# Attention weights split and node sums added on VectorE and ScalarE, and loads reordered around the edge stage

**Trace summary.** How to read it: one execution, slowest core, us unless ns; L and a number is a source line. 1 busy time by engine, 2 the same in 40 slices (tenths; PEclk the granted TensorE clock), 3 DMA queues, 4 the chain that set the end, 5 groups by cost and what they waited for, 6 DMA issues and landing times. The chain is left out here.

```text
span 1554.2 us, 29164 instructions
## 1 busy us (share of the span) xinstructions
PE 1383.5 (89%) x10530; PEld 1012.0 (65%) x10530; DVE 933.5 (60%) x2198; ACT 583.6 (38%) x895; POOL 146.3 (9%) x121
## 2 busy tenths in 40 slices
PE   4899999999878999989998899996999999993587
PEld 1355555555656666658887788884788777772565
DVE  5866666676367778767557544432775934666332
ACT  2111111111277998855333333220444333443332
POOL 0000000000022000016500700000000030101000
PEclk9999999999989999999998999998899999996699
DMA  8977777787240000020041000001101121100101
GB/s 268 315 252 246 246 256 253 253 281 266 100 129 2 2 2 2 3 75 1 1 166 55 1 1 1 1 0 37 52 1 57 41 72 45 36 1 0 55 27 41
DMA packets 87202, 141.53 MB, mean 91 GB/s; under 512 B 21690, under 2 KB 23226, under 8 KB 87082
## 3 DMA queue, kind: packets, MB, share of 16 engines
q1 hardware_dynamic: 82056, 128.43, 25.5%
q10 hardware_dynamic: 5026, 11.46, 2.2%
HBM read 131.62 MB, written 8.24 MB: 90 GB/s over the span
## 5 line engine op out<-in xcount | busy, mean ns | idle before, releaser
L385 PE MATMUL banks<-raw,oh_d 128*64 128x512 f32 (+1 forms) x720 | 192.2, 611 | 29.0 <-DMA raw<-in_edge_attr_dram 28.9
L299 DVE TENSOR_SCALAR oh_s<-iota_s,src_f 128x1250 bf16<-128x1250 f16 x360 | 195.9, 544 | 0.6 <-issue 0.5
L297 DVE TENSOR_SCALAR oh_d<-iota_s,dst_f 128x64 f32<-128x64 f16 x360 | 90.5, 251 | 101.1 <-PE banks L385 68.7
L380 PEld LDWEIGHTS banks<-oh_s,oh_d 128*64 128x64 bf16 (+1 forms) x1080 | 65.2, 113 | 126.8 <-issue 111.1
L1064 DVE SCALAR_TENSOR_TENSOR er<-er,counts 125x500 f32<-125x500 f32 x160 | 115.7, 767 | 50.3 <-ACT er L1051 40.8
L380 PE MATMUL banks<-oh_s,oh_d 128*61 128x418 bf16 (+1 forms) x1080 | 132.3, 351 | 12.3 <-DVE oh_s L299 12.3
L1040 ACT ACTIVATE er<-banks,five 125x1000 f32<-125x1000 f32 x100 | 109.0, 1090 | 40.9 <-PE banks L986 38.7
L999 PE MATMUL banks<-er,vs 125*32 125x250 f32 x1600 | 106.6, 384 | 12.3 <-DVE er L1064 12.2
L1051 ACT ACTIVATE er<-er,five 125x1000 f32<-125x1000 f32 x100 | 112.1, 1121 | 0.0
L385 PEld LDWEIGHTS banks<-raw,oh_d 128*64 128x64 f32 (+1 forms) x720 | 51.5, 138 | 52.6 <-issue 36.3
L579 PE MATMUL banks<-moe_v2h,moe_ht 128*125 128x512 f32 x240 | 77.9, 399 | 0.0
(11 more groups left out here) (494 smaller groups left out, 3433.1 us busy)
## 6 DMA issues: line engine op xcount, KB each, us to landing
raw<-in_edge_attr_dram SPq DMA_DIRECT2D x360, 256.0 KB, 5.8
edge_counts<-cst ACTq DMA_DIRECT2D x5, 610.4 KB
gn_cin<-edge_counts SPq DMA_DIRECT2D x10, 305.2 KB
rows_x<-in_x_dram ACTq DMA_DIRECT2D x10, 250.0 KB
edge_sums<-es ACTq DMA_DIRECT2D x10, 250.0 KB
gn_ein<-edge_sums SPq DMA_DIRECT2D x10, 250.0 KB
out_dram<-rows_z SPq DMA_DIRECT2D x10, 250.0 KB
counts<-edge_counts SPq DMA_DIRECT2D x4, 610.4 KB
```

Of the source, the lines that this page charges most:

```text
L297: dve.tensor_scalar(oh_d[:, c, 0:hi - lo], iota_s[:, t * P + lo:t * P + hi], dst_f[:, ds(g, 1)], None, ALU.is_equal)
L299: dve.tensor_scalar(oh_s[:, c, 0:N], iota_s[:, 0:N], src_f[:, ds(g, 1)], None, ALU.is_equal).then_inc(s_oh[c], 8)
L380: pe.matmul(banks[lo:hi, 4 * s + b, 0:SW], oh_db[:, 2 * j + w, 0:hi - lo], oh_s[:, 2 * j + w, b * SW:(b + 1) * SW], start=start, stop=stop ...
L385: ins = pe.matmul(banks[lo:hi, 4 * s + 3, :], oh_d[:, 2 * j + w, 0:hi - lo], raw[:, NS * half + 2 * j + w, :], start=start, stop=stop, ski ...
```

**Old kernel.**

| what | value |
|---|---|
| time, median of 3 runs | 1565.71 us (1561.59 to 1568.0) |
| the profiled execution | 1556.43 us, span 1554.2 us |
| PE, TensorE products, busy | 1383.5 us, 89% of the span |
| DVE, VectorE, busy | 933.5 us, 60% |
| ACT, ScalarE, busy | 583.6 us, 38% |
| POOL, GpSimd, busy | 146.3 us, 9% |
| DMA moved | 141.53 MB |

**Computes.**

```python
xn = _layernorm(x, axis=-1)
Q = (xn @ Wq).reshape(N, H, d); K = (xn @ Wk).reshape(N, H, d); V = (xn @ Wv).reshape(N, H, d)
score = jnp.einsum('ehd,ehd->eh', K[src], Q[dst]) * scale
score = jnp.exp(jnp.clip(score, -5.0, 5.0))[..., None]
wV = jax.ops.segment_sum(V[src] * score, dst, num_segments=N)
Z = jax.ops.segment_sum(score, dst, num_segments=N)
h = xn + (wV / (Z + 1e-06)).reshape(N, D)
mean = jnp.mean(h, axis=0)            # over all nodes; the batch norm follows
...
x = x + batch_norm(h) + linear_attention(xn)   # the linear attention uses mix0_wqkv
```

**Change tried.** In the edge stage ScalarE issues the loads of the key and value weights first; the load of the query weights and of the second pair of node tiles comes after the root of the first pair's variance, and the rounding of the query weights after the first tile. ScalarE empties the counts bank ahead of the row-sum bank. In the last tile it loads the first pair's counts, into the place where the query weights were, and runs one exponential on a zeroed element. In the attention SyncE loads only the other counts. GpSimd still sets the constants and rounds three of the four key blocks; the split of the next stage's weights goes to ScalarE (rounded part) and VectorE (rest), one piece of 128x1024 each five units from unit 23 on, and the sum of the node rows goes to VectorE, tile by tile.

```diff
--- before
+++ after
@@ -144,7 +144,7 @@
         ct = sb("ct", [P, 3 * SW], F32)
         es = sb("es", [P, 2, D], F32)
         cst, kraw, qraw = early.cst, early.kraw, early.qraw
-        wk, (wq, wv) = early.wk, (sb.weights(nm, [128, KT, D]) for nm in ("wq", "wv"))
+        wk, wq, wv = early.wk, early.wq, sb.weights("wv", [128, KT, D])
         xn = sb("xn", [P, 2, D], F32)
         xt = [sb(nm, [128, KT, 2, P], F32R) for nm in ("xh", "xl")]
         split = Split(k, "akv", [piece for source, parts in zip(weights, (wk, wv, wq))
@@ -284,6 +284,7 @@
             for w in range(2):
                 link(dve.tensor_tensor(span[:, 2 + w, :, 0], span[:, 0, :, w], nf[:, 6, :], ALU.min))
                 link(dve.tensor_tensor(tab[:, 4 + w, :], span[:, 2 + w, :, 0], nf[:, 7, :], ALU.add))
+            link(dve.memset(early.warm[:, :], 0.0))
             dve.sem_inc(s_tab, 1)
             dve.wait_ge(s_big, 1)
             dve.wait_ge(s_dst, 3)
@@ -473,11 +474,12 @@
                 act.copy(kept(i, m), place(i, m)).then_inc(s_kqv, 1)
 
             rows_in(0)
-            split.load(act)
-            rows_in(1)
-            for n in range(len(split.pieces)):
+            split.load(act, 0, 4)
+            for n in range(4):
                 split.high(act, n)
             stats.root(act, 0)
+            rows_in(1)
+            split.load(act, 4, 6)
             high(0, 0)
             for t in range(NT):
                 s, i = t % 2, t // 2
@@ -486,9 +488,9 @@
                 if t >= 2:
                     act.wait_ge(s_ste[s], i * 16)
                     act.wait_ge(s_stc, i * 16)
-                act.copy(es[:, s, :], banks[:P, 4 * s + 3, :]).then_inc(s_es, 1)
                 act.copy(deg[:, t:t + 1], banks[:P, 4 * s + 2, N - 2 * SW:N - 2 * SW + 1])
                 act.copy(ct[:, :].rearrange("p (b f) -> p b f", b=3), banks[:P, 4 * s:4 * s + 3, 0:SW]).then_inc(s_ct, 1)
+                act.copy(es[:, s, :], banks[:P, 4 * s + 3, :]).then_inc(s_es, 1)
                 act.wait_ge(s_es, t + 1)
                 act.dma_start(esum_d[t], es[:, s, :]).then_inc(s_ste[s], 16)
                 act.wait_ge(s_tr, t + 1)
@@ -507,6 +509,9 @@
                 high(i, 1)
                 if i + 1 < NP:
                     stats.root(act, i + 1)
+                if i == 0:
+                    split.high(act, 4)
+                    split.high(act, 5)
                 if i + 2 < NP:
                     rows_in(i + 2)
                 for m in range(FIRST if i + 1 < NP else OUTS):
@@ -514,6 +519,9 @@
                     if m == FIRST and i + 1 == NP:
                         early.keys_high(act.copy, 0)
                         early.queries_high(act, 0)
+                if i + 1 == NP:
+                    act.dma_start(early.counts[:, :, :, :], counts_d[0]).then_inc(early.s_cnt, 16)
+                    act.activation(early.warm[:, 1:2], early.warm[:, 0:1], ACT.Exp)
 
 
 class Weights:
@@ -844,13 +852,12 @@
     def load(self, sp):
         sp.dma_start(self.ones[:, :], self.ones_in).then_inc(self.s_in, 16)
 
-    def pair(self, pool, i):
-        for t in range(2 * i, 2 * i + 2):
-            if t:
-                if t > 1:
-                    pool.wait_ge(self.s_sum, t - 1)
-                first = self.y[:, 0, :] if t == 1 else self.sums[:, :]
-                pool.tensor_tensor(self.sums[:, :], first, self.y[:, t, :], ALU.add).then_inc(self.s_sum, 1)
+    def tile(self, dve, t):
+        if t:
+            if t > 1:
+                dve.wait_ge(self.s_sum, t - 1)
+            first = self.y[:, 0, :] if t == 1 else self.sums[:, :]
+            dve.tensor_tensor(self.sums[:, :], first, self.y[:, t, :], ALU.add).then_inc(self.s_sum, 1)
 
     def mean(self, pe, out):
         pe.wait_ge(self.s_in, 16)
@@ -867,19 +875,21 @@
         self.qraw = yq[:, :, :].rearrange("p (i t) f -> p i (t f)", t=2)
         self.cst = sb("cst", [P, NT, 2, P], U16)
         self.wk = sb.weights("wk", [128, KT, D])
-        at = sb.spans[-2][0]
+        self.wq = sb.weights("wq", [128, KT, D])
+        self.warm = sb("warm", [1, 2], F32)
+        at = sb.spans[-5][0]
         self.kh = [k.nc.alloc_sbuf_tensor_at("kh0", [128, N], F32R, offset=at)]
-        self.qh = [k.nc.alloc_sbuf_tensor_at("qh0", [128, HP * 2 * P], F32R, offset=at + 5024)]
-        self.ql = [k.nc.alloc_sbuf_tensor_at("ql0", [128, HP * 2 * P], F32R, offset=at + 9056)]
-        self.s_stc = k.sem("s_stc")
+        places = at, sb.spans[-3][0]
+        self.qh = [k.nc.alloc_sbuf_tensor_at(f"qh{b}", [128, HP * 2 * P], F32R, offset=places[b] + 5024) for b in range(2)]
+        self.ql = [k.nc.alloc_sbuf_tensor_at(f"ql{b}", [128, HP * 2 * P], F32R, offset=places[b] + 9056) for b in range(2)]
+        self.counts = k.nc.alloc_sbuf_tensor_at("counts0", [P, NT, 2, P], U16, offset=places[1])
+        self.s_stc, self.s_cnt = k.sem("s_stc"), k.sem("s_cnt0")
         self.s_kh = [k.sem(f"s_kh{p}") for p in range(HP)]
         self.s_kl = [k.sem(f"s_kl{p}") for p in range(HP)]
         self.s_qh, self.s_ql = k.sem("s_qh"), k.sem("s_ql")
 
     def rest(self, sb):
         self.kh += [sb(f"kh{p}", [128, N], F32R) for p in range(1, HP)]
-        self.qh += [sb("qh1", [128, HP * 2 * P], F32R)]
-        self.ql += [sb("ql1", [128, HP * 2 * P], F32R)]
 
     def keys_high(self, copy, p):
         copy(self.kh[p][:, :], self.kraw[:, p, :]).then_inc(self.s_kh[p], 1)
@@ -915,14 +925,14 @@
         added = NodeSums(k, y[:P, :, :], ones_in)
         early.rest(sb)
         kh, kl, qh, ql = early.kh, early.kl, early.qh, early.ql
-        counts = sb("counts", [P, NP - 1, NT, 2, P], U16)
+        counts = [early.counts] + [sb(f"counts{i}", [P, NT, 2, P], U16) for i in range(1, NP - 1)] + [early.cst]
         er = sb("er", [P, RING, 2, 4 * P], F32)
         so = sb("so", [128, 2, 4 * P], F32)
         zr = sb("zr", [P, 2, 2, 4], F32)
         ones = sb("ones", [P, 32], F32)
         zsel = sb("zsel", [128, 2], F32)
         five = sb("five", [P, 2], F32)
-        s_cnt = [k.sem(f"s_cnt{i}") for i in range(NP - 1)]
+        s_cnt = [early.s_cnt] + [k.sem(f"s_cnt{i}") for i in range(1, NP - 1)]
         s_c = k.sem("s_c")
         s_s = k.sem("s_s")
         s_r = k.sem("s_r")
@@ -943,8 +953,8 @@
 
         @block.sync
         def _(sp):
-            for i in range(NP - 1):
-                sp.dma_start(counts[:, i, :, :, :], counts_d[i]).then_inc(s_cnt[i], 16)
+            for i in range(1, NP - 1):
+                sp.dma_start(counts[i][:, :, :, :], counts_d[i]).then_inc(s_cnt[i], 16)
             mixed.w.load(sp)
             added.load(sp)
             sp.wait_ge(early.s_stc, NP * 16)
@@ -961,11 +971,6 @@
             pool.wait_ge(s_c, 5)
             for p in range(1, HP):
                 early.keys_high(pool.tensor_copy, p)
-            for n in range(len(mixed.w.pieces)):
-                mixed.w.split(pool, n)
-            for i in range(NP):
-                pool.wait_ge(s_on, HP * (i + 1))
-                added.pair(pool, i)
 
         @block.tensor
         def _(pe):
@@ -1047,6 +1052,8 @@
                     early.queries_high(act, n // NU + 1)
                 if n + 1 < TOTAL:
                     rect(n + 1)
+                if n >= NU and n % UNITS == 3 and n // UNITS - HP < len(mixed.w.pieces):
+                    mixed.w.high(act, n // UNITS - HP)
                 act.wait_ge(s_r, n + 1)
                 act.activation(er[:, n % RING, :, :], er[:, n % RING, :, :], ACT.Exp,
                                bias=five[:, 1:2]).then_inc(s_e, 1)
@@ -1058,7 +1065,7 @@
                 dve.wait_ge(s_e, n + 1)
                 if n % NU == 0 and i + 1 < NP:
                     dve.wait_ge(s_cnt[i], 16)
-                cnt = (counts[:, i] if i + 1 < NP else early.cst)[:, 2 * u:2 * u + 2, :, :].rearrange("p j g d -> p (j g d)")
+                cnt = counts[i][:, 2 * u:2 * u + 2, :, :].rearrange("p j g d -> p (j g d)")
                 for e in range(2):
                     a = er[:, n % RING, e, :]
                     dve.scalar_tensor_tensor(a, a, HI, cnt, ALU.min, ALU.mult).then_inc(s_p, 1)
@@ -1101,12 +1108,20 @@
                     own_rows(2 * i + m // 2 - 1)
                 if m == 9 and i + 1 < NP:
                     early.queries_low(dve, i + 1)
+                if n >= NU and n % UNITS == 0 and 1 <= n // UNITS - HP <= len(mixed.w.pieces):
+                    mixed.w.low(dve, n // UNITS - HP - 1)
+                if n >= NU and n % NU in (7, 12):
+                    dve.wait_ge(s_on, HP * i)
+                    added.tile(dve, 2 * (i - 1) + n % NU // 12)
                 if n >= 6 and n % UNITS == 1:
                     out(n - 2)
                 if n >= 9 and n % UNITS == 4:
                     divide(n - 5)
             out(TOTAL - 1)
             divide(TOTAL - 1)
+            dve.wait_ge(s_on, HP * NP)
+            for t in range(NT - 2, NT):
+                added.tile(dve, t)
     return mixed, added
 
 
```

**Forecast.** TensorE was taken to set the pace of the attention's units where work was added, the saturated DMA to bound the edge stage's start; -7 - 8 - 1.5 + 1 = -15.5 us gave 1550, with an allowance 1551 us, range 1543 to 1560.

**After the run.** The edit saved 1.3% of the run time.

| kernel | time, median | profiled execution, span |
|---|---|---|
| before | 1566.86 us (1561.59 to 1571.95, 4 runs) | 1556.43 us, 1554.2 us |
| changed | 1547.44 us (1542.71 to 1549.63, 4 runs) | 1546.76 us, 1544.9 us |

The changed kernel takes 0.9872 of the time before, 95% interval 0.9832 to 0.9913: 1.3% less, 19.4 us between the medians. The two traced spans differ by 9.3 us only; the last two experiments deal with that.

A forecast was written before the change was run, and what follows sets the result against it.

The forecast's parts named there:

- Entry: Start of the attention: with first counts and exponential's table already there, VectorE begins near 430 us, not 436.96; 7 us saved.
- First quarter: Attention's units up to 472.95 us: without GpSimd's weight split beside VectorE's work, about 8 us come back.
- Work added to ScalarE and VectorE: Attention units paced by TensorE: four ScalarE copies of about 1 us, about 10 us more on VectorE; 1 us charged.
- Exit: End of the attention: last two node sums take VectorE about 1.1 us instead of GpSimd's 2.60; 1.5 us saved.
- Start: Start of the edge stage: first edge rows land some 3 us earlier, but with the DMA saturated nothing is gained.

The follow-up runs named there:

- the last two experiments: Second executions, nothing newly changed, of the kernel before (1566.33 us) and of the changed kernel with GpSimd's weight split put back (1562.07 us).

**Why the prediction was right in its sum, and where its terms were off.**

The forecast was 1551 us in a range of 1543 to 1560 us; the kernel takes 1547.44 us, 19.4 us less than before where 15.5 were added up. The main cause of the gain is the attention stage, 19.72 us shorter in the trace (260.51 to 240.79 us, and 260.74 us in a second trace of the kernel before): VectorE no longer stands behind GpSimd's weight split, and no longer waits at the start for the first counts and the exponential's table. Two parts of it were undone alone. With GpSimd's split of the next stage's weights put back, the attention is 8.39 us longer again (9.26 us in a second execution); with the early load of the first counts and of the exponential's table taken back, 6.37 us. The other 5 us were not undone by a run of their own.

The attention walks 100 units; in each VectorE weighs the scores (it clips them and multiplies them by the counts, two operations of 0.63 us). Stage by stage the 19.72 us are 7.05 at the entry, 1.23 in units 0 to 7, 8.69 in units 8 to 11, 1.48 from there to the last division, and 1.27 at the exit.

The sum came out near by some luck. The attention gave 4 us more than its terms, and the edge stage, put at nothing, lost 3.0 us between the first traces of the two kernels, 4.8 between the means of the traces with the old and the new order of emptying the banks. Together the two stages account for 15 to 17 of the 19.4 us between the medians; what the rest is was not shown.

- **Entry, 7 us expected, as VectorE need no more wait for the first counts and for the table.** VectorE stood idle for 8.41 us. The first exponential, behind a table load of 1.28 us, was done 5.66 us before the counts came; the two make 6.94 us. The way from the attention's first instruction to the first weighing went from 12.99 to 5.94 us, 7.05 saved, so the reading was right. Undone alone the early loads cost 6.37 us: 5.17 us of a later first weighing and 1.20 us more over units 0 to 7; the ring of five buffers made none of it good. The counts then landed after 11.11 us and not 12.99, mostly because the attention itself began later.
- **First quarter, 8 us expected, as GpSimd's weight split and VectorE were read as hindering each other.** VectorE's weighing operations went from 0.63 us to about 2 us while GpSimd split weights beside them. Four units took 17.66 us before and 8.97 us now. Putting the split back alone brought the loss back (17.67 us; TensorE busy 13.17 of 20 us instead of 19.70), with the transfers about the same. The trace also tells how: each of the seven slow weighing operations there, of 1.50 to 2.85 us, ends 0.53 or 0.54 us after one of GpSimd's instructions ends. And it tells which operations suffer: under one GpSimd subtraction a VectorE copy that reads a PSUM bank took its usual 0.67 us, and the next operation, with two inputs in SBUF, took 2.24 us. The Trainium skill says this as a rule (SBUF — State Buffer, Who interferes with whom): a VectorE instruction with two SBUF inputs contends with a GpSimd instruction that reads SBUF, and one with at most one such input, outside the modes that use two ports, does not. The trace agrees on both halves, with the 2.24 and the 0.67 us.
- **Work added to ScalarE and VectorE, 1 us charged.** No cost of it can be seen. From unit 12 to the last division the changed kernel takes 205.89 us; with the copies and subtractions back on GpSimd it took 205.59 and 206.20 us in two executions, and the kernel before, with the node sums on GpSimd too, 207.37 us. There was room: in the changed kernel's attention VectorE's weighings still wait 49.6 us in all for exponentials, and ScalarE 19.5 us for scores. The term was mis-sized: 1 us was charged, and over that whole stretch 1.48 us were won.
- **Exit, 1.5 us expected, as VectorE would do the last two node sums in 1.1 us.** The two sums took GpSimd 2.60 us and take VectorE 1.42 us; the way out shortened by 1.27 us.
- **Start, nothing expected from the moved loads.** The first product with edge rows came not 3 but 5.7 us earlier (25.62 to 19.96 us), and nothing of it was left at the end of the second tile (97.77 us before, 98.19 now). The transfers were full there, as read; the moved loads left them mostly idle between 14 and 18 us (DMA share 0.34 and 0.17) and were paid for later. With the old order of loads put back alone, the second tile ended at 96.61 us and the kernel took 1544.85 us, inside the changed kernel's range.
- **The step that was missing: the order in which ScalarE empties the banks.** It now empties the counts ahead of the row sums, and the prediction gave this no term. It delays the last store of row sums, which ends the edge stage, and so held up the attention by 0.9 us: with the old order put back alone the attention began 0.80 instead of 2.23 us after the last rounding of counts, against 0.5 us won by the earlier counts. Where the row sums come first the last tile also ended earlier, at 417.0 to 418.7 us in three traces against 420.1 to 422.8 in five; that goes with this order under either order of the loads, and its way is not shown. The attention begins at 422.2 to 424.0 us in the three and at 426.3 to 429.0 us in the five.

The traced spans alone would have said 9.3 us. In the first trace of the kernel before, the expert stage, a later stage that the change doesn't touch, ran at a granted clock of 0.97 and took 234.8 us; in the changed kernel's it ran at 0.94 and took 242.3 us. A second execution of the kernel before took 242.9 us for it, at 0.94: the longer stage comes without the change too.

**What to carry to other kernels.**

Look at the engine that is not the bottleneck by what its neighbour's operations take while it works: GpSimd was busy 9% of the span, and 17 us of its work cost 8 us of the attention stage. A transfer that the next stage waits for first can often be started in the last tile of the stage before, in space that is free by then; one that was only moved into a stretch where the transfers were full gained nothing here, though the first product came 5.7 us earlier. Give a change of order a term of its own: which store ends the stage, and does it now come later? Compare stages by landmarks in the traces before comparing spans, and look at a kernel's stages in more than one execution.

**What the runs showed of the hardware that was not expected.**

TensorE's granted clock fell in stretches in which the profile shows no gap of TensorE. In the changed kernel's expert stage, a later stage of expert matrix products that the change doesn't touch, two neighbouring stretches of 10 us (busy us of TensorE, its weight loads, VectorE, ScalarE and GpSimd, granted clock, DMA share, GB/s) have TensorE busy throughout; the mean of 0.71 is part 2.4 GHz, part 1.2 GHz. The ends of products are modelled in the profile, so short gaps can be hidden in it:

```profile
907.00:917.00 10.00, 10.00 (x48) 7.61 (x48) 2.78 (x7) 3.40 (x6) 0.00 (x0) 1.00 0.00 0
917.00:927.00 10.00, 10.00 (x45) 7.86 (x44) 4.49 (x23) 0.22 (x1) 0.00 (x0) 0.71 0.00 0
```

The same stage kept 1.00 for 160 us after its first 40 in one execution of the kernel before (234.8 us) and took 8 us longer in another (242.9 us), with the clock at 0.91 in two stretches of 40 us. Over 19 runs of that kernel on one chip the time went from 1550.8 us at a mean granted clock of 0.956 to 1572.4 us at 0.944.
